# Row and column comparisons on VectorE: in turn, in place of three rows and then three columns

## The diff under test

In each window VectorE makes the comparisons in the order row 0, column 0, row 1, column 1, row 2, column 2. The wait for `key_rel` stands behind the first row in place of the third, and the register of the block is read at the start. The block's work stays ahead of the column that it stood ahead of, so it now also stands ahead of the rows that follow.

```diff
             def window_hots(it, u, j):
 
 
+                b = bass.ds(dve.snap(blk, min_val=0, max_val=NBLK - 2), 1)
                 dve.wait_ge(win_mm, it * WPS + (2 * u + j + 1))
                 for v in range(WVIS):
                     dve.tensor_scalar(row_hot[:, j, v, :], iota_l[:, :], keys[:, 2 * u + j, v, 1:2], None,
                                       ALU.is_equal)
-                if j == 0:
-                    dve.wait_ge(key_rel_ready, it * U + (u + 1))
-                b = bass.ds(dve.snap(blk, min_val=0, max_val=NBLK - 2), 1)
-                for v in range(WVIS):
+                    if (j, v) == (0, 0):
+                        dve.wait_ge(key_rel_ready, it * U + (u + 1))
                     if (u, j) == (1, 1) and v < 2:
                         blk_layer(v, it, 0, b)
                     if (u, j, v) == (3, 1, 1):
```

## The program it belongs to

```python
h = relu(layernorm(x))
msg = einsum('ebo,eb->eo', einsum('ei,bio->ebo', h[src], weight), w_comp[etype]) * edge_weight[:, None]
x = x + relu(segment_sum(msg, dst, 6250) + bias)
h = relu(layernorm(x))

def conv(x, W_l, b_l, W_r):
    agg = segment_sum(x[src], dst, 6250)
    cnt = segment_sum(ones(E), dst, 6250)
    return (agg / maximum(cnt, 1)[:, None]) @ W_l + b_l + x @ W_r

x = x + conv(relu(conv(h, W1_l, b1, W1_r)), W2_l, b2, W2_r)
```

## Baseline

| | |
|---|---|
| time, median of 3 | 2419.76 us |
| the profiled execution: time, span | 2422.8 us, 2421.0 us |
| busy: ScalarE (ACT) | 1885.8 us, 78% |
| busy: TensorE matmul (PE) | 1713.5 us, 71% |
| busy: GpSimd (POOL) | 1599.3 us, 66% |
| busy: VectorE (DVE) | 1588.5 us, 66% |
| first and last gather start | 73.2 us, 2131.1 us |
| chain that ended last | GpSimd 51%, issue 20%, TensorE 18% |

### Its profile

How to read it: one execution, slowest core, us unless ns; L and a number is a source line. 1 busy time by engine, 2 the same in 40 slices (tenths; PEclk the granted TensorE clock), 3 DMA queues, 4 the chain that set the end, 5 groups by cost and what they waited for, 6 DMA issues and landing times.

```text
span 2421.0 us, 65157 instructions
## 1 busy us (share of the span) xinstructions
PE 1713.5 (71%) x16490; PEld 1126.2 (47%) x16491; DVE 1588.5 (66%) x7261; ACT 1885.8 (78%) x3221; POOL 1599.3 (66%) x1598
## 2 busy tenths in 40 slices
PE   1377776776666777777776766766777766669999
PEld 1244444444444444444444444444454444447665
DVE  6677777677676767667676776777776777733200
ACT  3499998899988988889888898898989898841000
POOL 2777777777777777777777777777777777710000
PEclk8578766667676676666666676777666777679999
DMA  5322222222222222222222222222222222259284
GB/s 148 100 58 66 66 59 57 67 59 61 57 66 58 66 58 58 65 52 66 58 66 58 58 67 56 61 58 66 59 66 58 59 66 59 58 136 298 83 294 169
DMA packets 301458, 196.20 MB, mean 81 GB/s; under 512 B 182769, under 2 KB 247705, under 8 KB 300925
## 3 DMA queue, kind: packets, MB, share of 16 engines
q1 hardware_dynamic: 242679, 136.61, 19.8%
q0 software_dynamic: 50512, 52.28, 11.6%
q10 hardware_dynamic: 8000, 5.00, 0.7%
HBM read 145.31 MB, written 49.20 MB: 80 GB/s over the span
## 4 chain that ended last, share of the span: by engine, by line
POOL 51%; issue 20%; PE 18%; DMA 3%; ACT 3%; DVE 2%; POOLq 1%; SPq 1%; DVEq 1%; ACTq 0%
POOL rows L581 51%; PE ps L1448 8%; PE ps L1320 4%; ACT arena_win L705 2%; DMA rows<-table,idx 2%; PE ps L1337 2%; PE ps L1370 1%; PE ps L1458 1%; DVE arena_win L1046 1%; POOLq L579 1%; SPq L388 1%; PE ps L1481 1%; PE ps L1461 0%; DMA keys_dram<-arena_coef 0%; POOLq L577 0%
## 5 line engine op out<-in xcount | busy, mean ns | idle before, releaser
L581 POOL DMA_INDIRECT rows<-table,idx x1568 | 1581.2, 1008 | 483.4 <-issue 476.4
L702 ACT ACTIVATE edge_rows_f<-ps 128x392 fp8e4<-128x392 f32 x784 | 1476.4, 1883 | 236.8 <-PE ps L1320 234.9
L1320 PE MATMUL ps<-arena_win 128*128 128x392 bf16 x2352 | 748.6, 446 | 222.1 <-ACT arena_win L705 151.0
L1032 DVE TENSOR_SCALAR arena_win<-iota_l,keys 128x128 bf16<-128x128 f16 x2352 | 467.6, 271 | 344.2 <-PE ps L1320 339.2
L1046 DVE TENSOR_SCALAR arena_win<-iota_q,key_rel 128x392 bf16<-128x392 f16 x2352 | 671.3, 329 | 0.0
L705 ACT ACTIVATE arena_win<-ps,neg_exact 128x392 bf16<-128x392 f32 x784 | 646.9, 825 | 0.0
L1337 PE MATMUL ps<-wts,rows 128*64 128x48 f32 x6272 | 360.9, 275 | 311.2 <-DMA rows<-table,idx 277.3
L1337 PEld LDWEIGHTS ps<-wts,rows 128*64 128x64 f32 x6272 | 310.5, 186 | 514.8 <-issue 427.7
L1320 PEld LDWEIGHTS ps<-arena_win 128*128 128x128 bf16 x2352 | 209.7, 116 | 439.0 <-ACT arena_win L705 261.6
L1370 PEld LDWEIGHTS ps<-edge_rows_f,arena_rows 128*97 128x97 bf16 x4802 | 333.9, 159 | 29.5 <-issue 12.6
L1370 PE MATMUL ps<-edge_rows_f,arena_rows 128*97 128x64 fp8e4 x4802 | 328.9, 235 | 0.0
(11 more groups left out here) (175 smaller groups left out, 1108.3 us busy)
## 6 DMA issues: line engine op xcount, KB each, us to landing
a_dram<-edge_rows_f SPq DMA_DIRECT2D x101, 392.0 KB
types<-types_dram SPq DMA_DIRECT2D x204, 128.0 KB
rows<-table,idx POOLq DMA_INDIRECT x1568
keys<-keys_dram SPq DMA_DIRECT2D x784, 3.0 KB
arena_cols<-a_dram SPq DMA_DIRECT2D x4, 3136.0 KB, 10.3
acc<-a_dram SPq DMA_DIRECT2D x4, 3136.0 KB, 11.1
arena_coef<-a_dram SPq DMA_DIRECT2D x4, 3136.0 KB, 10.6
early_dram<-edge_rows_f SPq DMA_DIRECT2D x101, 28.0 KB
```

The lines of the kernel that those rows point to most:

```text
L581: pool.indirect_dma_start(rows[:, u, t, :], None, tables[k], bass.IndirectOffsetOnAxis(ap=idx[:, u, t:t + 1].bitcast(u32), axis=0),).then_ ...
L702: act.activation(a_half[:, s // HW, :, (s % HW) * WD:(s % HW + 1) * WD].rearrange("p b d -> p d b"), win.rearrange("p (d b) -> p d b", b=N ...
L1032: dve.tensor_scalar(row_hot[:, j, v, :], iota_l[:, :], keys[:, 2 * u + j, v, 1:2], None, ALU.is_equal)
L1320: ins = pe.matmul(ps[:, 3 + j, 0:WCOL], row_hot[:, j, v, :], col_hot[:, j, v, :], start=v == 0, stop=v == WVIS - 1)
```

## A guess before measuring

GpSimd's gathers were taken to bound the aggregation loop; the change adds 0 us on the path, plus or minus a few us in gather length, giving 2419 us, range 2407 to 2430, with 0.78 for within 0.5%.

## Measured

The changed kernel takes 2403.84 us (median of 8 runs, 2400.81 to 2406.57); the kernel before, on the same chip, 2421.03 us (8 runs, 2401.65 to 2424.96).

What follows compares the result with a forecast made beforehand.

Steps and rivals of the forecast that it cites:

- That GpSimd sets the time: Aggregation loop: 1568 gathers of 1.008 us, 0.30 us apart, 2065 us in all; GpSimd hardly waits for other engines.
- That VectorE's work stays the same: Each window of the loop: VectorE does the same six comparisons; only their order is new.
- That TensorE's operands are ready at the same moment: Each window: rows (0.57 us) and columns (0.77 us) run back to back; TensorE waits for the last of six either way.
- the price of up to 17 us: Windows with block work: two rows added behind the wait for TensorE, at most 0.35 us, 49 times; should be absorbed.
- The step, put at 41.6 us: Length of one loop step, against which at most 0.35 us of added rows was set.
- The step that failed: Gathers' own length: 0.94 us at best, 1.008 us average, surplus about 105 us; new order shifts it a few us either way.
- the comparisons are the same six: VectorE in each window: three row and three column comparisons remain, with only their order new.

## Afterwards

### Why the prediction of no change was wrong

**The main cause.** GpSimd's gathers set the time of the loop, and they wait for VectorE within their own duration. The change made the gathers 25.0 us shorter in total (1581.2 to 1556.2 us busy, the pauses between them unchanged at 483.4 us); the tail behind the loop gave 4.7 us back; that, with a first gather 0.5 us later, is the gain of 19.7 us between the two profiled executions (17.2 us between the medians). The gathers became shorter by the new order of the comparisons: of the gathers that start while VectorE is at the second column comparison of a group's first window there were 143 before and 130 after (a gather is put to the VectorE instruction that had started last 0.1 us after its own start). Before, they waited 33.3 us in total, with 30 single waits of 0.76 to 1.34 us, through the third column, the weighing (VectorE's multiplication of the one-hot matrices by the edge weights, 0.55 us) and even the next rows. With a row between each two columns they waited 7.1 us in total and 0.13 us at most. That is 26.2 us less. A second place of the kind is the first column of a group's second window: 63 gathers waited 13.2 us there before, 63 waited 1.4 us after. All other places together took 12.9 us more, in shorter single waits, so that the 26.2 us come near the whole 25.0 us by chance.

**That GpSimd sets the time** was right. In the profiled executions of the two kernels and of six variants its pauses came to 483.3 to 483.5 us, and the times went with its gathers: totals of 1547.0 to 1556.4 us in profiled executions of 2390.2 to 2403.1 us, 1564.3 us in one of 2404.4 us, and 1581.2 us in the one of before, 2422.8 us.

**That VectorE's work stays the same** was right: it was busy for 1588.5 us before and 1588.3 us after. That TensorE's operands are ready at the same moment held only nearly: between 100 and 2120 us TensorE's waits for the column comparisons came to 62.6 us before and 80.6 us after, which cost nothing, since GpSimd's pauses did not grow. The rows that now come behind the wait for a block's product cost nothing that can be seen; the price of up to 17 us that was put on them was rightly expected to be absorbed. (The step, put at 41.6 us, was 42.0 us long before the change; no sum goes by it.)

**The step that failed** is the size of one term. The prediction saw that the gathers lasted 1.008 us on average against 0.94 us at best, a surplus of about 105 us, and that a new order might move it, but put that at "a few us either way". It was 25 us, all in one direction. The mean hid how it was made: the median gather took 0.944 us, and 53 of the 1568 took 1.5 us or longer and made 43.6 us of the 107 us. The step from "the comparisons are the same six" to "their order hardly matters to the gathers" had no reason behind it; the order decides how long a gather is held.

**What holds the gathers** was read off the times, since the profile has no record of what a gather waits for within its own duration. Before the change 888 of 4704 comparisons took over 20 ns longer than 245 ns (rows) or 312 ns (columns): 714 of them ended within 0.2 us behind the end of a gather, and the other 174 between 0.2 and 0.3 us behind the start of one; of the 3016 that ended elsewhere none did. Each side keeps the other out. The Trainium skill, in "SBUF — State Buffer", section "Who interferes with whom", says that VectorE in a two-port mode and GpSimd take a shared port pair exclusively and that the one that comes second fully blocks, for the other's whole instruction; the waits and the stretched comparisons agree with it, though no run here shows in which mode the comparisons ran. That a gather is passed over by several VectorE instructions in a row, up to 1.34 us before the change, is more than that sentence says. Why a row between two columns lets the gather in, where a further column often does not, stays open.

**Order or place.** With the moved wait and register read alone, and the old order, the kernel took 2421.6 us, ratio 0.9998 (0.9966 to 1.0029): these parts do nothing that shows. With the new order in the first window of each group alone it took 2401.9 us (0.9929), in the first two groups of a step alone 2392.3 us (0.9891). Both speak for the order; but the old order with VectorE's work 0.075 us later in each step took 2404.2 us (0.9935), as good as the change, and 0.15 us later 2394.6 us on a chip where the kernel before took 2433.8 us (0.9839). The changed kernel with the 0.075 us took 2396.2 us there (0.9843). So the theory that the order is needed fell. The traces show two different remedies. Take the gathers that started between 0.02 and 0.14 us behind the start of the first window's second column. With the old order 28 of 85 were held for 0.5 us or longer. With the new order 107 started there, and 104 with the new order 0.075 us later, and none was held: the new order takes away the long waits in the bad place. With the old order 0.075 and 0.15 us later only 14 and 16 started there, and none of these was held: a shift takes the gathers out of it. The old order happened to stand in that place, and the two remedies are worth about the same here. What puts the kernel before in that place, and why its time wanders (2401.65 to 2424.96 us beside the change), stays open. Most of what the new order took away lies at the fifth to eighth gather of a step, where VectorE, after about 3 us of idle time at the start of the step, works without a pause (a surplus over 0.94 us each of 40.9 us before, 14.5 us after; the other gathers 66.4 and 67.8 us). The shift of 0.075 us took about half of its gain elsewhere (24.5 and 48.6 us).

### What to carry to other kernels

Where GpSimd's gathers set the time, look at the longest of them and not at their mean: if the shortest and the median agree and a few are double, ask what VectorE runs beside those few. A run of VectorE instructions can hold a gather for several of them; here taking rows and columns in turn, and moving the run by less than 0.1 us, were worth about the same. A gain of this kind should be tried at more than one small shift before it is put down to the edit that brought it.

### What was not expected of the hardware

- A gather of 0.94 us took up to 2.28 us beside VectorE's work, waiting through as many as six of its instructions; with a row between the columns the wait within the first window's second column was 0.13 us at most, and 0.26 us with VectorE's work 0.075 us later.
- Gathers also wait for VectorE's float32 multiplication of two operands in SBUF (the weighing, 0.55 us): before the change 108 gathers that started in it waited to its end, up to 0.38 us, about 30 us in total.
- One VectorE instruction more in each step, 49 in all, made the kernel 0.65% faster.
